# Loading the last expert rows in one piece: 127-row transfers in place of 112 rows plus a separate strip, and the gate's bias loaded into its weight tile

## The chip, the core and the metric

The kernel runs on one core of one Trainium2 chip. The metric is the device time in microseconds (us). Before the change the median of three runs is 1047.91 us (1047.71 to 1048.02). Faster, unchanged and slower are told against that.

## The reference

The block is a "macaron" layer on x of shape (4, 2048, 256), all in float32: a mixture-of-experts feed-forward at half weight, a three-neighbour attention, and the same feed-forward again.

```python
def ffn(x, We, be, Wg, bg):                     # We (8, 256, 256), be (8, 256), Wg (256, 8), bg (8,)
    x_flat = x.reshape(-1, 256)
    gates = softmax(x_flat @ Wg + bg)
    topk_gates, topk_idx = top_k(gates, 2)
    topk_gates = topk_gates / sum(topk_gates, axis=1, keepdims=True)
    expert_out = einsum('nd,edo->neo', x_flat, We) + be
    return sum(take(expert_out, topk_idx) * topk_gates[:, :, None], axis=1)

def attn(x, Wp, bp, Wq, bq, Wk, bk, Wv, bv, Wo, bo):      # 16 heads of 16
    xp = x @ Wp.T + bp
    q, k, v = (xp @ Wq.T + bq) * 16 ** -0.5, xp @ Wk.T + bk, xp @ Wv.T + bv
    # each position attends to its left neighbour, itself and its right one, around the sequence
    return softmax(q . k[neighbours]) . v[neighbours] @ Wo.T + bo

x = x + 0.5 * ffn(layernorm(x)); x = x + attn(layernorm(x)); x = x + 0.5 * ffn(layernorm(x))
```

## The kernel before, in words

The 8192 rows are cut into 64 tiles of 128 rows, taken two at a time as 32 pairs. One long software pipeline runs over steps s from -1 to 35: in step s one pair is in the first feed-forward, an earlier one in the attention, an earlier one still in the second feed-forward. Each engine has its own program, written out by hand in a fixed order, and semaphores tie them together. There is no scheduler. What stands first in an engine's list holds up all behind it.

Every expert is computed for every row. The products are done in three passes (high part by high part, low weight part, low row part: lines 958, 959, 960), so each weight tile is needed as a rounded copy (`we_hi`, ScalarE, line 501) and a remainder (`we_lo`, VectorE, line 801). The eight experts lie in four banks b of two experts, 512 columns each.

A bias costs no pass of its own. A normalised row sums to zero over its 256 values, so the last weight row may be subtracted from all others (lines 794 and 795); its place, partition 127 of the second half, is then free for the bias, and the rows' last value is set to 1. So `we_raw[:, 0]` holds rows 0 to 127 of each expert, `we_raw[0:127, 1]` holds rows 128 to 254, `we_raw[127, 1]` the bias `be`, and `we_last` is row 255 copied to all partitions. The gate's weights go the same way, in `wg_raw` and `wg_last`, but there its bias comes in through a zeroed tile `wg_bias`, added on line 810.

All weights come in at the start on SyncE's DMA queue (lines 227 to 244), in this order: the first pair of x (`x_in`), `be` (line 230), a strip of 15 rows of all experts (line 231), then for each bank b the broadcast last row (line 235), the first 128 rows (line 237) and 112 more rows (line 239), each 1 KB per row and expert; then the five 256x256 attention matrices (line 242) and the second pair of x (line 244). The bank's three transfers count on `we_loaded[b]`; the matrices Wq, Wk, Wv, Wo on `w_loaded`. ScalarE's queue brings the gate's weights (lines 417 to 420).

In the first step (`first_body` of each engine) VectorE waits for `wg_loaded`, then for `be_loaded`, then per bank for `we_loaded[b]` (`we_set_step`). TensorE does transposes, gate logits, the products of banks 0 and 1 (`ffn_step`), then `wT_step` (line 1069), which waits for `w_loaded` at 64, `wo_step`, the products of banks 2 and 3, and the product of the attention's weights (`wqkv_step`, lines 1092 and 1095). Everything later follows from there.

Later SyncE copies 31-row pieces between partitions (lines 255 and 257, `moved_qk`, `moved_v`, `moved_x1_bo`), and at the end it stores four 31-row pieces of the result (line 267).

Of the kernel before, what the change touches and what calls it, by code (L numbers as in the profile page):

```python
# [22 lines left out]
B, S, D, H, E = 4, 2048, 256, 16, 8  # L23
DH = D // H
PART = 128
TILES = B * S // PART
ROWS = S // TILES
KB = D // PART
# [6 lines left out]
LAST = D - 1  # L35
# [43 lines left out]
def build(nc, x, Wp, bp, Wq, bq, Wk, bk, Wv, bv, Wo, bo, We, be, Wg, bg, out):  # L79
    f32, f32r, u32 = mybir.dt.float32, mybir.dt.float32r, mybir.dt.uint32  # L80
    ACT, ALU, AX = mybir.ActivationFunctionType, mybir.AluOpType, mybir.AxisListType
# [7 lines left out]
    with ExitStack() as ctx:  # L89
        def sb(name, shape, dt=f32):  # L90
            return ctx.enter_context(nc.sbuf_tensor(name, shape, dt))
# [17 lines left out]
        wg_last = sb("wg_last", [PART, E])  # L109
# [16 lines left out]
        w_raw = sb("w_raw", [PART, 5, KB, D])  # L126
        we_last = sb("we_last", [PART, E * D])
        wT, wp = sb("wT", [PART, KB, 3 * D]), sb("wp", [PART, KB, D])
        wg_raw, wg_bias = sb("wg_raw", [PART, KB, E]), sb("wg_bias", [PART, E])

        x_in = sb("x_in", [PART, 4, 2, D])
        stats = sb("stats", [PART, 3, 2, 6])
# [92 lines left out]
        @block.sync  # L225
        def _(sp):
            sp.dma_start(x_in[:, 0, :, :], x_tiles[:, 0:2, :]).then_inc(x_loaded[0], 16)

            most_rows = 7 * (PART // 8)
            sp.dma_start(we_raw[PART - 1:PART, 1, :], be.rearrange("(o e) n -> o (e n)", o=1)).then_inc(be_loaded, 16)  # L230
            sp.dma_start(we_raw[most_rows:PART - 1, 1, :].rearrange("p (e n) -> p e n", e=E),
                         We[:, PART + most_rows:LAST, :].rearrange("e p n -> p e n")).then_inc(be_loaded, 16)
            for b in range(4):
                at, experts = slice(b * BANK, (b + 1) * BANK), slice(2 * b, 2 * b + 2)
                sp.dma_start(we_last[:, at].rearrange("p (e n) -> p e n", e=2),
                             We[experts, LAST, :].partition_broadcast(PART)).then_inc(we_loaded[b], 16)
                sp.dma_start(we_raw[:, 0, at].rearrange("p (e n) -> p e n", e=2),
                             We[experts, 0:PART, :].rearrange("e p n -> p e n")).then_inc(we_loaded[b], 16)
                sp.dma_start(we_raw[0:most_rows, 1, at].rearrange("p (e n) -> p e n", e=2),
                             We[experts, PART:PART + most_rows, :].rearrange("e p n -> p e n")).then_inc(we_loaded[b], 16)  # L240
            for w, W in ((4, Wp), (0, Wq), (1, Wk), (2, Wv), (3, Wo)):
                sp.dma_start(w_raw[:, w, :, :], W.rearrange("(k p) n -> p k n", p=PART)).then_inc(
                    w_loaded if w < 4 else wp_loaded, 16)
# [45 lines left out]

        @block.gpsimd  # L290
        def _(pool):
            nc.gpsimd.memset(wg_bias[:], 0.0)
            nc.gpsimd.memset(ident[:], 0.0).then_inc(ident_set, 1)
            pool.wait_ge(ident_set, 1)
            nc.gpsimd.affine_select(out=ident[:], in_=ident[:], compare_op=ALU.not_equal, fill=1.0, base=0,
# [118 lines left out]
        @block.scalar  # L414
        def _(act):

            act.dma_start(wg_raw[:], Wg.rearrange("(k p) e -> p k e", p=PART)).then_inc(wg_loaded, 16)
            act.dma_start(wg_last[:], Wg[LAST, :].partition_broadcast(PART)).then_inc(wg_loaded, 16)
            act.wait_ge(ident_set, 1)
            act.dma_start(wg_bias[PART - 1:PART, :], bg.rearrange("(o e) -> o e", o=1)).then_inc(wg_loaded, 16)  # L420

            def hi_step(i, n):
                act.wait_ge(T_done[i], n.times(1, 1))
# [77 lines left out]
                nc.scalar.copy(we_hi[:, :, b * BANK:(b + 1) * BANK], we_raw[:, :, b * BANK:(b + 1) * BANK]).then_inc(we_hi_done, 1)  # L501

            def first_body(s):
                act.wait_ge(wg_set, 2)
                act.wait_ge(consts_set, 1)
                for f in range(NF):
                    last = nc.scalar.copy(wg[:, f, :, f, 0].bitcast(f32r), wg_raw[:])
                last.then_inc(wg_hi_done, 1)
                we_hi_step(0)
                hi_step(TA, s + 1)  # L510
                flat_step(s + 1)
                we_hi_step(1)
                second_step(s + 1, gates_of(s))
                we_hi_step(2)
                we_hi_step(3)
                act.wait_ge(wT_done, 1)
                for w, bank in enumerate((mix_bank[0], mix_bank[1], tr_bank[0])):
                    nc.scalar.copy(wT[:, :, w * D:(w + 1) * D], bank[:, :].rearrange("p (k n) -> p k n", k=KB)).then_inc(wT_copied, 1)
                scale_step(FFN1, s + 1, 0, (0,))
                act.wait_ge(wo_done, 1)  # L520
                nc.scalar.copy(wo_hi[:], tr_bank[1][:, :].rearrange("p (k n) -> p k n", k=KB)).then_inc(wo_hi_done, 1)
                normalise_step(LN1, s + 2)
                for k in range(KB):
                    act.wait_ge(wqkv_done, k + 1)
                    nc.scalar.copy(wqkv_hi[:, k, 0:2 * D], mix_bank[k][:, :])
                    nc.scalar.copy(wqkv_hi[:, k, 2 * D:3 * D], tr_bank[k][:, 0:D]).then_inc(wqkv_hi_done, 1)
# [87 lines left out]
        def _(dve):  # L614
# [188 lines left out]
            def first_body(s):  # L803
                dve.wait_ge(consts_set, 1)
                stats_step(LN1, s + 1)
                dve.wait_ge(wg_loaded, 16 * 3)
                nc.vector.tensor_tensor(wg_raw[:], wg_raw[:], wg_last[:].unsqueeze(1).to_broadcast([PART, KB, E]),
                                        ALU.subtract).then_inc(wg_set, 1)
                dve.wait_ge(wg_set, 1)
                nc.vector.tensor_tensor(wg_raw[:, 1, :], wg_raw[:, 1, :], wg_bias[:], ALU.add).then_inc(wg_set, 1)  # L810
                dve.wait_ge(be_loaded, 32)
                we_set_step(0)
                dve.wait_ge(wg_hi_done, 1)
                for f in range(NF):
# [401 lines left out]
```

## Time and profile before

| what | value |
|---|---|
| time, median of 3 (lowest to highest) | 1047.91 us (1047.71 to 1048.02) |
| the profiled execution: its own time | 1047.91 us |
| its span, first to last instruction | 1046.1 us |
| TensorE matmul busy | 1003.8 us (96%) |
| VectorE busy | 868.5 us (83%) |
| GpSimd busy | 634.6 us (61%) |
| ScalarE busy | 464.8 us (44%) |
| mean granted TensorE clock | 0.993 |
| DMA packets, data | 14029, 23.51 MB |

The profile is one execution. Its engines are PE (TensorE matmuls), PEld (TensorE weight loads), DVE (VectorE), ACT (ScalarE), POOL (GpSimd); SPq, ACTq and POOLq are the queues in which SyncE, ScalarE and GpSimd issue transfers. A DMA share of 1.00 means that all 16 DMA engines move data; one alone is 1/16, or 0.0625. A number such as L239 is a line of the kernel before. The busy shares are means over a thousand microseconds of steady work; the change acts in the first 25.

### The profile page before, as it was taken

To read this page: it belongs to the slowest core of one execution; us is meant where nothing else is said; L and a number is where in the kernel's file an instruction comes from. 1 tells how busy PE (TensorE), PEld (TensorE's weight loads), DVE (VectorE), ACT (ScalarE), POOL (GpSimd) and SP (SyncE) were. 2 spreads that over 40 slices of the span, in tenths; PEclk is the share of its full clock that TensorE was granted. 3 is DMA by queue.
4 is the path that set the end of the run, shared out by engine and by line. 5 is a ranking of instruction groups with operands and counts; after the bars stand their busy time and mean duration, and the time that the engine had idled before them with its cause. 6 is when DMAs were issued, how large, how long until landed. Compare 5 with 4: busy or idle time off the path is not lost.

```text
span 1046.1 us, 16806 instructions
## 1 busy us (share of the span) xinstructions
PE 1003.8 (96%) x5102; PEld 824.2 (79%) x5102; DVE 868.5 (83%) x2324; ACT 464.8 (44%) x1052; POOL 634.6 (61%) x892
## 2 busy tenths in 40 slices
PE   4999899999999999999999999999999999999885
PEld 3687688888888888888888888888888888887664
DVE  5559978898888898888889888888988888888783
ACT  3454444444444444444444444444444444444331
POOL 2566566766666666666676666667666666654343
PEclk9999999999999999999999999999999999999997
DMA  7001000000000000000000000000000000000000
GB/s 196 21 29 43 1 21 21 21 21 2 20 22 21 21 21 18 5 21 21 22 20 21 14 8 21 21 21 21 21 9 13 21 22 21 11 11 1 20 12 21
DMA packets 14029, 23.51 MB, mean 22 GB/s; under 512 B 2790, under 2 KB 7390, under 8 KB 13938
## 3 DMA queue, kind: packets, MB, share of 16 engines
q1 hardware_dynamic: 10433, 14.42, 4.2%
q0 software_dynamic: 3088, 8.00, 2.7%
q8 instruction: 41, 0.67, 0.3%
q14 instruction: 49, 0.40, 0.1%
q10 hardware_dynamic: 418, 0.01, 0.0%
HBM read 12.99 MB, written 8.39 MB: 20 GB/s over the span
## 4 chain that ended last, share of the span: by engine, by line
PE 86%; DVE 8%; issue 2%; POOL 1%; ACT 1%; DMA 1%; SPq 0%; POOLq 0%; ACTq 0%; DVEq 0%
PE ffn_bank L958 20%; PE ffn_bank L960 20%; PE ffn_bank L959 20%; PE tr_bank L995 5%; PE mix_bank L958 4%; PE mix_bank L959 4%; PE mix_bank L960 4%; PE tr_bank L1010 3%; PE tr_bank L958 1%; PE tr_bank L960 1%; PE tr_bank L959 1%; DVE chain_sum L701 1%; PE tr_bank L1017 1%; DVE stats L626 1%; DVE score L733 1%
## 5 line engine op out<-in xcount | busy, mean ns | idle before, releaser
L958 PE MATMUL ffn_bank<-we_hi,T_hi 128*128 128x512 f32 x1024 | 409.8, 400 | 7.2 <-DVE chain_sum L701 6.1
L960 PE MATMUL ffn_bank<-we_hi,T_lo 128*128 128x512 f32 x1024 | 400.8, 391 | 0.0
L959 PE MATMUL ffn_bank<-we_lo,T_hi 128*128 128x512 f32 x1024 | 400.5, 391 | 0.0
L465 ACT ACTIVATE we_raw<-ffn_bank,gate 128x256 f32<-128x256 f32 x512 | 210.4, 470 | 186.6 <-PE ffn_bank L960 172.8
L332 POOL TENSOR_TENSOR chain_sum<-chain_sum,we_raw 128x512 f32<-128x512 f32 x128 | 166.2, 1298 | 198.3 <-DVE chain_sum L701 198.0
L958 PEld LDWEIGHTS ffn_bank<-we_hi,T_hi 128*128 128x128 f32 x1024 | 193.0, 189 | 51.6 <-DVE chain_sum L701 11.8
L960 PEld LDWEIGHTS ffn_bank<-we_hi,T_lo 128*128 128x128 f32 x1024 | 192.8, 188 | 42.1
L959 PEld LDWEIGHTS ffn_bank<-we_lo,T_hi 128*128 128x128 f32 x1024 | 193.4, 189 | 35.3
L701 DVE SCALAR_TENSOR_TENSOR chain_sum<-ffn_bank,gate,we_raw 128x256 f32<-128x256 f32 x256 | 111.2, 474 | 44.3 <-ACT we_raw L465 35.9
L701 DVE SCALAR_TENSOR_TENSOR chain_sum<-ffn_bank,gate,chain_sum 128x256 f32<-128x256 f32 x256 | 111.2, 475 | 19.6 <-PE ffn_bank L960 19.6
L320 POOL TENSOR_TENSOR var_eps<-mean_var,eps 128x2 f32<-128x2 f32 x96 | 27.8, 289 | 161.1 <-DVE mean_var L629 161.1
L431 ACT CAST T_hi<-tr_bank 128x512 fp32r<-128x512 f32 x128 | 72.4, 597 | 101.0 <-PE tr_bank L995 101.0
L449 ACT ACTIVATE normed<-x,shift,rstd 128x255 f32<-128x255 f32 x128 | 69.7, 594 | 69.4 <-POOL shift L325 69.3
L958 PE MATMUL mix_bank<-wqkv_hi,T_hi 128*128 128x512 f32 (+1 forms) x256 | 90.4, 353 | 1.0 <-DVE T_lo L634 1.0
L634 DVE TENSOR_TENSOR T_lo<-tr_bank,T_hi 128x512 fp32r<-128x512 f32 x128 | 84.7, 682 | 7.3 <-ACT T_hi L431 7.1
L959 PE MATMUL mix_bank<-wqkv_lo,T_hi 128*128 128x512 f32 (+1 forms) x256 | 86.7, 339 | 0.0
L960 PE MATMUL mix_bank<-wqkv_hi,T_lo 128*128 128x512 f32 (+1 forms) x256 | 86.6, 338 | 0.0
L375 POOL DMA_INDIRECT x_in<-in_L_attn_x,x_row x60 | 70.6, 1176 | 13.8 <-issue 13.8
L323 POOL TENSOR_TENSOR rstd<-var_eps,minus_half 128x2 f32<-128x2 f32 x96 | 71.1, 741 | 0.0
L765 DVE TENSOR_TENSOR prod<-v,prob 128x512 f32<-128x512 f32 (+1 forms) x112 | 61.3, 604 | 0.1
L995 PE MATMUL tr_bank<-ident,normed 128*128 128x128 f32 x384 | 53.0, 274 | 8.5 <-ACT normed L449 8.5
L346 POOL TENSOR_TENSOR x<-pool_sum,chain_sum 128x256 f32<-128x256 f32 x64 | 56.4, 882 | 5.0
(112 smaller groups left out, 1465.5 us busy)
## 6 DMA issues: line engine op xcount, KB each, us to landing
out_x<-y SPq DMA_DIRECT2D x31, 256.0 KB, 2.0
we_last<-in_L_ffn_We SPq DMA_DIRECT2D x4, 256.0 KB, 6.1
we_raw<-in_L_ffn_We SPq DMA_DIRECT2D x4, 256.0 KB, 6.5
x_in<-in_L_attn_x,x_row POOLq DMA_INDIRECT x60, 3.2
we_raw<-in_L_ffn_We SPq DMA_DIRECT2D x4, 224.0 KB, 7.5
x_in<-in_L_attn_x SPq DMA_DIRECT2D x2, 256.0 KB, 5.3
moved_qk<-qk SPq DMA_DIRECT2D x4, 124.0 KB
w_raw<-in_L_attn_Wp SPq DMA_DIRECT2D x1, 256.0 KB, 8.6
```

The costliest lines, as they stand in the source:

```text
L323: nc.gpsimd.tensor_tensor(rstd[:, ln], var_eps[:, ln], minus_half[:], ALU.pow).then_inc(done, 1)
L332: nc.gpsimd.tensor_tensor(chain_sum[:, f, t], chain_sum[:, f, t], scaled[:, f, t, 1], ALU.add).then_inc(done, 1)
L375: nc.gpsimd.indirect_dma_start(out=x_in[:, n.const % 4, t, :], out_offset=None, in_=x_rows[:, :], in_offset=bass.IndirectOffsetOnAxis(ap=x ...
L431: nc.scalar.copy(halves(i, n)[0][:].rearrange("p t k n -> p (t k n)"), t_bank[i][:, :]).then_inc(hi_done[i], 1)
L449: nc.scalar.activation(normed[:, ln, t, 0:LAST], source[:, t, 0:LAST], ACT.Identity, scale=rstd[:, ln, t:t + 1], bias=shift[:, ln, t:t + 1 ...
L465: last = nc.scalar.activation(scaled[:, f, t, half, j], ffn_bank[b][:, j * D:(j + 1) * D], ACT.Copy, scale=gate[:, 2 * f + t, e:e + 1])
L634: nc.vector.tensor_tensor(lo[:].rearrange("p t k n -> p (t k n)"), t_bank[i][:, :], hi[:].rearrange("p t k n -> p (t k n)").bitcast(f32), ...
L701: nc.vector.scalar_tensor_tensor(out=chain_sum[:, f, t, j], in0=ffn_bank[b][:, j * D:(j + 1) * D], scalar=gate[:, 2 * f + t, e:e + 1], in1 ...
L958: nc.tensor.matmul(dest, hi[:, t, k, :], w_hi_[:, k, c0:c1], start=(first and k == 0), stop=False, skip_group_check=not first)
L959: nc.tensor.matmul(dest, hi[:, t, k, :], w_lo_[:, k, c0:c1], start=False, stop=False, skip_group_check=not first)
L960: last = nc.tensor.matmul(dest, lo[:, t, k, :], w_hi_[:, k, c0:c1], start=False, stop=(k == KB - 1), skip_group_check=not first)
L995: last = nc.tensor.transpose(t_bank[i][:, at:at + PART], source[:, t, k * PART:(k + 1) * PART], ident[:])
```

## The change

The strip of 15 rows on line 231 goes, and the bank transfers of line 239 take 127 rows in place of 112. The gate's weights come in three pieces and a broadcast: 128 rows, 127 rows, and the bias straight into partition 127. `wg_bias`, its memset on GpSimd, ScalarE's wait for it and the add on line 810 go; the subtraction of line 807 becomes two, over 128 and 127 partitions. The semaphore counts follow.

```diff
@@ SyncE
-            most_rows = 7 * (PART // 8)
             sp.dma_start(we_raw[PART - 1:PART, 1, :], be.rearrange("(o e) n -> o (e n)", o=1)).then_inc(be_loaded, 16)
-            sp.dma_start(we_raw[most_rows:PART - 1, 1, :].rearrange("p (e n) -> p e n", e=E),
-                         We[:, PART + most_rows:LAST, :].rearrange("e p n -> p e n")).then_inc(be_loaded, 16)
...
-                sp.dma_start(we_raw[0:most_rows, 1, at].rearrange("p (e n) -> p e n", e=2),
-                             We[experts, PART:PART + most_rows, :].rearrange("e p n -> p e n")).then_inc(we_loaded[b], 16)
+                sp.dma_start(we_raw[0:PART - 1, 1, at].rearrange("p (e n) -> p e n", e=2),
+                             We[experts, PART:LAST, :].rearrange("e p n -> p e n")).then_inc(we_loaded[b], 16)
@@ GpSimd
-            nc.gpsimd.memset(wg_bias[:], 0.0)
@@ ScalarE
-            act.dma_start(wg_raw[:], Wg.rearrange("(k p) e -> p k e", p=PART)).then_inc(wg_loaded, 16)
+            act.dma_start(wg_raw[:, 0, :], Wg[0:PART, :]).then_inc(wg_loaded, 16)
+            act.dma_start(wg_raw[0:PART - 1, 1, :], Wg[PART:LAST, :]).then_inc(wg_loaded, 16)
+            act.dma_start(wg_raw[PART - 1:PART, 1, :], bg.rearrange("(o e) -> o e", o=1)).then_inc(wg_loaded, 16)
             act.dma_start(wg_last[:], Wg[LAST, :].partition_broadcast(PART)).then_inc(wg_loaded, 16)
-            act.wait_ge(ident_set, 1)
-            act.dma_start(wg_bias[PART - 1:PART, :], bg.rearrange("(o e) -> o e", o=1)).then_inc(wg_loaded, 16)
...
-                act.wait_ge(wg_set, 2)
+                act.wait_ge(wg_set, 1)
@@ VectorE
-                dve.wait_ge(wg_loaded, 16 * 3)
-                nc.vector.tensor_tensor(wg_raw[:], wg_raw[:], wg_last[:].unsqueeze(1).to_broadcast([PART, KB, E]),
+                dve.wait_ge(wg_loaded, 16 * 4)
+                nc.vector.tensor_tensor(wg_raw[:, 0, :], wg_raw[:, 0, :], wg_last[:], ALU.subtract)
+                nc.vector.tensor_tensor(wg_raw[0:PART - 1, 1, :], wg_raw[0:PART - 1, 1, :], wg_last[0:PART - 1, :],
                                         ALU.subtract).then_inc(wg_set, 1)
-                dve.wait_ge(wg_set, 1)
-                nc.vector.tensor_tensor(wg_raw[:, 1, :], wg_raw[:, 1, :], wg_bias[:], ALU.add).then_inc(wg_set, 1)
-                dve.wait_ge(be_loaded, 32)
+                dve.wait_ge(be_loaded, 16)
```

SyncE's queue at the start of the program, before the change: the order of the first transfers with their shapes (partitions x experts x columns).

```order
L227 DMA x_in<-in_L_attn_x 128x512
L230 DMA we_raw<-in_L_ffn_be 1x2048
L231 DMA we_raw<-in_L_ffn_We 15x8x256
L235 DMA we_last<-in_L_ffn_We 128x2x256
L237 DMA we_raw<-in_L_ffn_We 128x2x256
L239 DMA we_raw<-in_L_ffn_We 112x2x256
```

The same place with the change (lines 231, 233 and 235 are now the three transfers of a bank).

```order
L227 DMA x_in<-in_L_attn_x 128x512
L228 DMA we_raw<-in_L_ffn_be 1x2048
L231 DMA we_last<-in_L_ffn_We 128x2x256
L233 DMA we_raw<-in_L_ffn_We 128x2x256
L235 DMA we_raw<-in_L_ffn_We 127x2x256
```

One transfer fewer stands ahead of bank 0, and the third transfer of each of the four banks has 127 leading rows where it had 112. The attention's matrices and the second pair of x still stand behind all of them. The piece that SyncE copies later keeps its shape; beside it the single-row copy is cut into 16:

```order
L255 DMA moved_qk<-qk 31x1024
L257 DMA moved_qk<-qk 1x16x64
```

## Rows read from the trace of the kernel before

**Rows 1.** The page: span, busy in 40 slices, chain by engine.
```profile
span 1046.1 us, 16806 instructions
PE   4999899999999999999999999999999999999885
PE 86%; DVE 8%; issue 2%; POOL 1%; ACT 1%; DMA 1%; SPq 0%; POOLq 0%; ACTq 0%; DVEq 0%
```

**Rows 2.** Timeline of PE and PEld, start: start us, us, what [idle before <-releaser].
```profile
8.12 1.08 PE L995 MATMUL tr_bank<-ident,normed 128*128 128x128 f32 x4 [8.12 <-ACT normed L449]
...
16.86 0.63 PE L959 MATMUL ffn_bank<-we_lo,T_hi 128*128 128x512 f32 x1
...
18.84 0.39 PE L958 MATMUL ffn_bank<-we_hi,T_hi 128*128 128x512 f32 x1
...
20.48 1.10 PE L1069 MATMUL mix_bank<-ident,w_raw 128*128 128x128 f32 x8 [0.79 <-DMA w_raw<-in_L_attn_Wo]
...
21.41 0.60 PE L1069 MATMUL tr_bank<-ident,w_raw 128*128 128x128 f32 x4
...
24.83 0.19 PEld L958 LDWEIGHTS ffn_bank<-we_hi,T_hi 128*128 128x128 f32 x1 [1.43 <-DVE we_lo L801]
24.83 0.50 PE L958 MATMUL ffn_bank<-we_hi,T_hi 128*128 128x512 f32 x1 [1.00 <-DVE we_lo L801]
```

**Rows 3.** Timeline of DVE, start.
```profile
4.38 0.75 DVE L626 BATCH_NORM_STATS2 stats<-x_in 128x6 f32<-128x256 f32 x2 [4.38 <-DMA x_in<-in_L_attn_x]
...
5.68 0.18 DVE L807 TENSOR_TENSOR wg_raw<-wg_raw,wg_last 128x16 f32<-128x16 f32 x1 [0.27 <-DMA wg_bias<-in_L_ffn_bg]
...
5.90 0.19 DVE L810 TENSOR_TENSOR wg_raw<-wg_raw,wg_bias 128x8 f32<-128x8 f32 x1
...
9.43 0.69 DVE L794 TENSOR_TENSOR we_raw<-we_raw,we_last 128x512 f32<-128x512 f32 x1 [3.34 <-DMA we_raw<-in_L_ffn_We]
...
17.60 0.69 DVE L794 TENSOR_TENSOR we_raw<-we_raw,we_last 128x512 f32<-128x512 f32 x1
...
21.14 0.69 DVE L794 TENSOR_TENSOR we_raw<-we_raw,we_last 128x512 f32<-128x512 f32 x1
```

**Rows 4.** Windows: us, busy of each engine, PEclk, DMA share, GB/s.
```profile
4.00:20.00 16.00, 7.16 (x22) 4.63 (x22) 10.12 (x32) 5.38 (x10) 4.50 (x10) 1.00 1.04 291
...
70.00:79.00 9.00, 9.00 (x49) 7.36 (x47) 6.00 (x27) 4.33 (x10) 5.11 (x11) 1.00 0.07 26
1042.00:1045.00 3.00, 0.00 (x0) 0.00 (x0) 0.00 (x0) 0.00 (x0) 0.00 (x0) 0.50 0.07 24
```

**Rows 5.** DMA issues that run in the window 70 to 79 us.
```profile
moved_v<-v SPq DMA_DIRECT2D x2, 62.0 KB
```

**Rows 6.** DMA packets, 1042 to 1045 us; then packets 1039 to 1045.2, and its issues.
```profile
DMA packets 73, 0.07 MB, mean 24 GB/s; under 512 B 2, under 2 KB 73, under 8 KB 73
...
DMA packets 135, 0.13 MB, mean 21 GB/s; under 512 B 8, under 2 KB 135, under 8 KB 135
...
out_x<-y SPq DMA_DIRECT2D x2, 31.0 KB
```

**Rows 7.** Timeline of SyncE's queue: the start, then 62.70 to 68.86 us.
```profile
1.57 0.34 SPq L231 DMA_DIRECT2D we_raw<-in_L_ffn_We  x1
...
13.06 0.82 SPq L242 DMA_DIRECT2D w_raw<-in_L_attn_Wo  x1
...
62.70 0.60 SPq L255 DMA_DIRECT2D moved_qk<-qk  x1
63.34 4.83 SPq L257 DMA_DIRECT2D moved_qk<-qk  x1
```

**Rows 8.** DMA, window 2 to 6 us: packets, and ScalarE's queue (q10).
```profile
DMA packets 1096, 0.78 MB, mean 195 GB/s; under 512 B 464, under 2 KB 984, under 8 KB 1095
...
q10 hardware_dynamic: 418, 0.01, 5.8%
```

**Rows 9.** DMA, window 4 to 20 us: GB/s in 40 slices, GpSimd's queue (q0).
```profile
GB/s 131 123 179 289 284 256 230 276 289 346 348 297 300 271 320 328 307 305 316 236 226 314 291 305 309 296 295 271 336 341 315 297 333 389 384 384 407 374 213 136
...
q0 software_dynamic: 208, 0.14, 3.8%
```

More of the change, by code:

```diff
@@ L128, in build @@
         wT, wp = sb("wT", [PART, KB, 3 * D]), sb("wp", [PART, KB, D])
-        wg_raw, wg_bias = sb("wg_raw", [PART, KB, E]), sb("wg_bias", [PART, E])
+        wg_raw = sb("wg_raw", [PART, KB, E])
         x_in = sb("x_in", [PART, 4, 2, D])
```

## The prediction

> **What bounds the kernel now.** I read the page first: TensorE is busy in nine or more tenths of nearly every slice, and it holds 86% of the chain that ended last [rows 1]. The exception is the first slice, a 4. The steady part has the same instructions before and after, so a change to the loads can act in two ways only: through the length of the start, which moves everything behind it, or not at all. In the start I read the timeline of TensorE and VectorE for who waits. VectorE stands 3.34 us at 9.43 for the last transfer of bank 0 [rows 3]. After that the banks go by at VectorE's and ScalarE's own pace, until TensorE reaches the attention matrices at 20.48, for which it waits 0.79 us on the transfer of Wo [rows 2]. So the start is already close to its transfers: all 16 DMA engines are busy from 4 to 20 us (share 1.04, 291 GB/s) [rows 4]. There is next to no cover for a load that gets longer.
>
> **What a row count does to a transfer.** The third transfer of a bank moves 254 pieces of 1 KB (127 rows, 2 experts) in place of 224. By bytes that is nothing: the strip's 120 pieces are gone and 4 x 30 come back. The question is over how many of the 16 engines a transfer of 127 rows is spread. The trace has two stretches in which only transfers of another odd, prime row count run: the 31-row copies on line 255, and the 31-row stores on line 267. From 70 to 79 us the DMA share is 0.07 at 26 GB/s, from 1042 to 1045 us it is 0.07 at 24 GB/s [rows 4, 5, 6]. One engine of 16 is 0.0625. The first queue is not starved either: SyncE is held 4.83 us in the issue of one row, behind four 31-row copies that it has already handed over, where an issue takes 0.60 [rows 7]. So a 31-row transfer runs on one engine, one row after the other, while 15 stand idle. In the loads before the change (128, 112 and 15 rows) the share is 1.04, so those are spread.
>
> The Trainium skill states the rule for this ("DMA: Bandwidth & Descriptors", section "Why a DMA increments its semaphore by 16 and not by 1"): the number of engines is the largest one up to 16 that divides the slowest dimension of both sides, and it names 127 partitions as a case that gets one. By that rule the trace agrees for 31 rows (share 0.07); no run so far shows 127.
>
> I take it that 127, prime too, goes to one engine, and since SyncE's transfers start on the same low engine each time (the 31-row copies follow each other without overlap at 26 GB/s), all four share it.
>
> **The sum.** I follow that one engine. Its ring is served in order, and the transfers behind a bank have pieces on it too.
> - Pieces of 1 KB: per bank 16 of the broadcast row, 16 of the first half, 254 of the second, 286 in all; four banks make 1144, and the five matrices add 5 x 256 / 16 = 80. Together 1224.
> - Duration of one piece on an engine alone: from 1042 to 1045 us 73 packets, 2 of them small, so 71 of 1 KB in 3.00 us, 42.3 ns [rows 6]. These are stores; for loads from memory the trace has only the crowded stretch: 291 GB/s over 16 engines is 18.2 GB/s each, 56 ns a piece; its best slice, 407 GB/s, gives 25.4 GB/s, 40 ns [rows 4, 9]. The ends are 40 and 56 ns. I take 42.3, because 15 idle engines leave the memory uncrowded, and the best slice shows that a load can go that fast. 1224 x 42.3 ns = 51.8 us.
> - Other work on that engine: the gate's transfers have 127 + 8 + 8 + 1 = 144 small pieces there. 418 small packets took 5.8% of 16 engines in 4 us, 3.7 us, or 8.9 ns each [rows 8]: 1.3 us. GpSimd's queue took 3.8% of 16 us on each engine [rows 9]: 0.6 us. In 1039 to 1045.2 us the 127 pieces of the stores should have needed 5.4 us and had 6.2 [rows 6]: 0.8 us for stalls.
> - Start: the first x landed at 4.38 [rows 3]; with the bias row behind it (8 KB, 0.3 us) and its landing delay taken off, bank 0 begins there at about 4.2 us. Landing of the last piece: 0.3 us, estimated.
> - So the four matrices of `w_loaded` are in at 4.2 + 51.8 + 1.3 + 0.6 + 0.8 + 0.3 = 59.0 us, where TensorE had them at 20.48 [rows 2]. That is 38.5 us later. SyncE will be held in its issues for most of it; it issued Wo at 13.06 [rows 7], and has nothing else to do then.
>
> Bank 0 by the same count is in at 4.2 + 286 x 0.0423 + 1.3 = 17.6 us (9.43 before), and the next ones about 12 us apart (12.1), the fourth at about 55. Each is processed by VectorE, ScalarE and TensorE while the next one loads; that work fits into 12 us (the third and fourth bank's subtractions began 3.54 us apart before, at 17.60 and 21.14 [rows 3]), so it is hidden and only the end of the queue counts.
>
> **What changes behind the wait.** Bank 3's weights will be ready when TensorE comes to them, so its wait of 1.00 us (1.43 with the weight load's) at 24.83 goes [rows 2]. Against that, TensorE will have stood idle for some 20 us. At the start, after idling, its 128x512 matmuls took 0.63 us (the lower level, 1.2 GHz) and four transposes 1.08; later 0.39 (2.4 GHz) and 0.60 [rows 2], with a granted share of 1.00 throughout [rows 4]. If it comes back at the lower level, the 16 transposes alone cost (1.08 - 0.60) x 4 = 1.9 us more, against between nothing and some 3 us with the next bank's matmuls. I take 1.6. Net +0.3 us, with ends of -1.4 and +3.
>
> **The small edits.** One issue of 0.34 us goes from SyncE's queue ahead of bank 0 [rows 7]; an issue there is worth nothing where the engine's ring is the bound. ScalarE's wait for `ident`, GpSimd's memset and the add of 0.19 us [rows 3] go, a subtraction comes. The gate's 127 rows share the slow engine too: 1.1 us if alone (127 x 8.9 ns), 6.5 us if each piece alternates with one of 1 KB. VectorE waits for them ahead of bank 0, and then for bank 0 until 17.6, so either is hidden; if bank 0 came at 9.43 as before, up to some 4 us would show in VectorE's first wait. The second pair of x stands behind the matrices, a few packets more, and its first reader on VectorE comes behind the first chain of products. All this I put at 0.
>
> Sum: 1046.1 + 38.5 + 0.3 = 1084.9 us of span; the profiled execution took 1047.91, 1.8 more than its span, and it is itself the median of the runs. That gives 1086.7, and I say 1087 us.
>
> A second figure of the Trainium skill, on the same page ("Specifications"), is some 27 GiB/s for one engine. By it the 1224 pieces would need an estimated 43 us and the kernel some 1078 us; the rows show at most 26 GB/s for an engine that is alone, so the sum goes by them.
>
> **The rivals.**
> - *A. The 127 rows are spread as 128 are.* Then the bytes are those of before, the queue is one issue shorter, and the wait at 9.43 ends 0.3 to 0.4 us sooner: 1047.91 - 0.4 = 1047.5 us, no difference that can be measured, and not slower. For it: the single-row copy is cut into 16 parts by the program, so shapes can be rearranged on the way; 127 x 2 pieces could be too. Against it: the 31-row copies were not, and the order of instructions shows 127 leading as it shows 31. It decides if the DMA share stays near 1 in the first 20 us.
> - *B. One engine, but slower, as loads go in a crowd.* 56 ns a piece: 68.5 us in place of 51.8, so 16.7 more, 1104 us. For it: no lone engine that reads from memory is in the trace. Against it: the 407 GB/s slice. Between the two, 47 to 50 ns would give 1093 to 1096.
> - *C. Two engines, one for each expert.* Per engine 4 x (32 + 127) + 80 = 716 pieces, 30.3 us; the matrices at 37.5 us, 17 later: 1065 us. For it: the transfer's second dimension is 2. Against it: nothing in the trace splits so.
>
> **How the numbers follow.** One engine near 42 ns has 0.78, B and what lies toward it 0.12, C 0.04, A 0.06. The range goes from 1081 (40 ns a piece takes off 2.8, and a gain rather than a loss behind the wait 1.7, and small pieces at the least) to 1098 (some 51 ns). It leaves out A, C and the far end of B. A measurement of this kernel tells about 0.2%, 2 us, from no change. Slower by more: 0.94. Within: 0.05, all of it A. Faster: 0.01.
>
> **What would show it.** In the profile after: a DMA share of 0.07 at 24 to 26 GB/s from about 5 to 56 us, after a first burst; bank 0's subtraction on VectorE at about 17.6 and the others 12 us apart; the issues of the third transfer of a bank on SyncE held for some 10 us; TensorE waiting on the attention's matrices until about 59; behind that the same pattern, 38 to 39 us later throughout, and the same busy times. The prediction is wrong if the share stays near 1 in the first 20 us (A), at two engines' worth, 0.13 (C), if the rate of the lone engine is 18 GB/s (B), or if the start is longer as said and the end is not, which would mean slack in the pipeline that I have not seen.

## The result, and the profile after

The changed kernel takes 1084.73 us (median of 4 runs, 1083.58 to 1086.07), against 1047.81 for the kernel before in the same comparison. The ratio is 1.0355, with a 95% interval of 1.0338 to 1.0373: slower by 36.9 us. The profiled execution took 1085.55 us, its span is 1083.7, 37.6 more than the span before [rows 1].

First the page of the kernel after: span, TensorE's busy time and share, its busy tenths in 40 slices, GB/s moved in the same slices, and the chain by engine.

```profile
span 1083.7 us, 16805 instructions
PE 1007.0 (93%) x5102; PEld 827.0 (76%) x5102; DVE 868.4 (80%) x2324; ACT 464.8 (43%) x1052; POOL 634.2 (59%) x891
...
PE   1189999999999999999999999999999999999875
...
GB/s 88 93 19 30 36 14 21 20 20 16 7 20 21 21 20 20 20 21 3 19 21 20 20 21 20 21 16 6 21 20 21 20 20 20 11 11 1 11 19 21
...
PE 83%; DVE 7%; SPq 5%; issue 2%; POOL 1%; DMA 1%; ACT 0%; POOLq 0%; ACTq 0%; DVEq 0%
```

VectorE's and ScalarE's busy times are those of before, within 0.2 us, and TensorE's is 3 us longer. What has changed is two slices at the start, 1 and 1 where there was one 4 [rows 1], and SyncE's queue in the chain with 5%, where it had 0. The megabytes are the same (23.51).

VectorE's first instruction, which waits for x, its subtraction for the gate, and its first subtraction for each of the four banks, from the timeline of the kernel after (start us, us, instruction, idle time before it and what ended that). They answer to rows 3.

```profile
3.56 0.75 DVE L621 BATCH_NORM_STATS2 stats<-x_in 128x6 f32<-128x256 f32 x2 [3.56 <-DMA x_in<-in_L_attn_x]
...
8.23 0.17 DVE L802 TENSOR_TENSOR wg_raw<-wg_raw,wg_last 128x8 f32<-128x8 f32 x1 [3.63 <-DMA wg_last<-in_L_ffn_Wg]
...
17.42 0.69 DVE L789 TENSOR_TENSOR we_raw<-we_raw,we_last 128x512 f32<-128x512 f32 x1 [8.95 <-DMA we_raw<-in_L_ffn_We]
...
29.47 0.69 DVE L789 TENSOR_TENSOR we_raw<-we_raw,we_last 128x512 f32<-128x512 f32 x1 [7.34 <-DMA we_raw<-in_L_ffn_We]
...
41.63 0.69 DVE L789 TENSOR_TENSOR we_raw<-we_raw,we_last 128x512 f32<-128x512 f32 x1 [8.53 <-DMA we_raw<-in_L_ffn_We]
...
53.81 0.69 DVE L789 TENSOR_TENSOR we_raw<-we_raw,we_last 128x512 f32<-128x512 f32 x1 [8.55 <-DMA we_raw<-in_L_ffn_We]
```

Each bank now has to be waited for, and they come 12.05, 12.16 and 12.18 us apart; divided by 286 pieces that is 42.1 to 42.6 ns a piece. Next, two stretches of the windows view (columns as in rows 4), and after them the DMA's busy tenths and GB/s in 40 slices from 4 to 56 us.

```profile
15.00:24.00 9.00, 2.40 (x8) 1.64 (x9) 3.29 (x6) 1.89 (x3) 0.00 (x0) 1.00 0.07 25
28.00:36.00 8.00, 2.84 (x6) 1.82 (x6) 3.47 (x12) 1.15 (x2) 0.00 (x0) 1.00 0.07 24
```

```profile
DMA  8101134830000000470000000572000000487981
GB/s 244 47 23 26 57 87 119 199 132 24 24 24 24 24 24 28 151 264 32 24 24 24 24 24 24 151 228 71 24 24 24 24 24 24 121 299 254 292 258 54
```

Share 0.07 at 24 to 25 GB/s is one engine of 16, as in the 31-row transfers of rows 4. The bursts between, to 264 GB/s, are the other 15 engines: they fetch a bank's two 128-row transfers and then stand idle again. They do so every 12 us because SyncE is held in between, as its timeline shows:

```profile
2.91 8.76 SPq L231 DMA_DIRECT2D we_last<-in_L_ffn_We  x1
...
13.46 10.63 SPq L231 DMA_DIRECT2D we_last<-in_L_ffn_We  x1
...
25.55 10.64 SPq L231 DMA_DIRECT2D we_last<-in_L_ffn_We  x1
...
37.55 10.72 SPq L238 DMA_DIRECT2D w_raw<-in_L_attn_Wp  x1
```

And TensorE in the same kernel, at the place where it takes up the attention's matrices:

```profile
57.17 1.97 PE L1063 MATMUL mix_bank<-ident,w_raw 128*128 128x128 f32 x8 [21.09 <-DMA w_raw<-in_L_attn_Wo]
58.93 1.06 PE L1063 MATMUL tr_bank<-ident,w_raw 128*128 128x128 f32 x4
...
63.96 1.88 PE L1086 MATMUL mix_bank<-wT,wp 128*128 128x512 f32 x4
```

The product of the attention's weights in the kernel before, its first and its second half:

```profile
26.33 1.88 PE L1092 MATMUL mix_bank<-wT,wp 128*128 128x512 f32 x4
...
28.91 1.88 PE L1092 MATMUL mix_bank<-wT,wp 128*128 128x512 f32 x4
```

The transposes start 36.7 us later than in rows 2 (20.48), and the product of the attention's weights 37.6 us later (63.96 for 26.33). From there to the end of the span are 1019.8 us in both kernels. So all of the loss is made ahead of 64 us, none behind, and none comes back.

### The profile page after: what moved, and what is told of

It reads as the page before. It is cut to its first block, busy times and chain, and to the rows that moved or that the text cites. A ratio compares the mean times of both kernels' runs of the same rounds, so it can differ in the third digit from the quotient of the medians.

```text
span 1083.7 us, 16805 instructions
## 1 busy us (share of the span) xinstructions
PE 1007.0 (93%) x5102; PEld 827.0 (76%) x5102; DVE 868.4 (80%) x2324; ACT 464.8 (43%) x1052; POOL 634.2 (59%) x891
## 2 busy tenths in 40 slices
DMA packets 13954, 23.51 MB, mean 22 GB/s; under 512 B 2715, under 2 KB 7315, under 8 KB 13863
## 4 chain that ended last, share of the span: by engine, by line
PE 83%; DVE 7%; SPq 5%; issue 2%; POOL 1%; DMA 1%; ACT 0%; POOLq 0%; ACTq 0%; DVEq 0%
PE ffn_bank L952 20%; PE ffn_bank L954 19%; PE ffn_bank L953 19%; PE tr_bank L989 5%; PE mix_bank L952 4%; PE mix_bank L954 4%; PE mix_bank L953 4%; SPq L231 3%; PE tr_bank L1004 3%; PE tr_bank L952 1%; PE tr_bank L953 1%; PE tr_bank L954 1%; SPq L238 1%; DVE chain_sum L696 1%; PE tr_bank L1011 1%
```

## The experiments

### Which half of the change costs

`we_only` has the expert part alone (127-row banks, no strip), `gate_only` the gate part alone.

```diff
@@ we_only, against the kernel before
-            most_rows = 7 * (PART // 8)
+            most_rows = PART - 1
...
-            sp.dma_start(we_raw[most_rows:PART - 1, 1, :].rearrange("p (e n) -> p e n", e=E),
-                         We[:, PART + most_rows:LAST, :].rearrange("e p n -> p e n")).then_inc(be_loaded, 16)
...
-                dve.wait_ge(be_loaded, 32)
+                dve.wait_ge(be_loaded, 16)
@@ gate_only, against the kernel after: the same three edits undone
```

> The kernel before with the expert part of the change alone: bank transfers of 127 rows, no strip of 15 rows; the gate's weights as before. Theory (one DMA engine carries all 127-row pieces, 254 per bank at 42.3 ns): the matrices land some 36 to 37 us later than before, the whole kernel takes 1084 to 1085 us, all of the loss. Rival (the gate's 127 small pieces on that engine, or VectorE's later gate step, carry part of it): at least 3 us less, 1081 or below.

> The kernel after with the 15-row strip and the 112-row transfers put back, so only the gate's part of the change stands. Theory: the gate's weights land a little later (8 us where they landed at 5.7), still ahead of bank 0 at 9.4, so 1047.8 us within 1. Rival (it is late for VectorE's first step, or the removed wait and add count): a difference of 1 to 3 us either way, with VectorE's first subtraction of bank 0 moved by it.

Measured: `we_only` 1084.03 us (ratio 1.0351, 1.0335 to 1.0367), `gate_only` 1046.84 us (ratio 0.9993, 0.9984 to 1.0002). The expert part is all of the loss. The gate part makes no difference that can be told. But it has used up its cover, as the timeline of VectorE in `gate_only` shows:

```profile
8.93 0.17 DVE L805 TENSOR_TENSOR wg_raw<-wg_raw,wg_last 128x8 f32<-128x8 f32 x1 [3.40 <-DMA wg_last<-in_L_ffn_Wg]
9.01 0.16 DVE L806 TENSOR_TENSOR wg_raw<-wg_raw,wg_last 127x8 f32<-127x8 f32 x1
9.09 0.68 DVE L792 TENSOR_TENSOR we_raw<-we_raw,we_last 128x512 f32<-128x512 f32 x1
```

The gate's weights come at 8.93 us where they came at 5.68 [rows 3], and bank 0 follows with no wait at all. A loss of 3 us in that transfer is paid for by a wait of 3.34 us that stood behind it.

### How the number of engines follows from the row count

The kernel before with other row counts in the banks; the strip takes the rest of the 127. The edit is that of `rows126`; `rows124` and `rows122` have 124 and 122 in the same place.

```diff
-            most_rows = 7 * (PART // 8)
+            most_rows = 126
```

> The kernel before with banks of 126 rows and a strip of one row of all experts. Theory (126 = 14 x 9, so 14 engines of 18 pieces): per engine 4 x (32 + 18) + 80 + 1 = 281 pieces against 272 before: the matrices at most 0.5 us later, 1047.8 us within 1. Rival (anything but a multiple of 16 falls on one engine): 1084.

> The kernel before with banks of 124 rows and a strip of 3. Theory (the number of engines is the largest up to 16 that divides the row count, so 4): per engine 4 x (32 + 62) + 80 + 8 = 464 pieces of 42.3 ns, 19.6 us, matrices in at about 24, some 3.5 us later; bank 3's wait goes (1.4), so the kernel takes about 1050 us (1049 to 1052). Rival (every row count that is no multiple of 16 goes to one engine): 1084. Rival (bytes alone): 1047.8.

> The kernel before with banks of 122 rows and a strip of 5. Theory (122 = 2 x 61, so 2 engines): per engine 4 x (32 + 122) + 80 + 8 = 704 pieces of 42.3 ns, 29.8 us, matrices in at about 34, the kernel at about 1061.5 us (1060 to 1064). Rival (one engine for anything but a multiple of 16): 1084. Rival (bytes alone): 1047.8.

| bank rows | largest divisor up to 16 | median us | ratio (95%) | matrices taken up at |
|---|---|---|---|---|
| 112 (before) | 16 | 1047.6 | 1 | 20.48 |
| 126 | 14 | 1047.01 | 0.9992 (0.9983 to 1.0002) | 19.30 |
| 124 | 4 | 1055.50 | 1.0075 (1.0060 to 1.0091) | 27.89 |
| 122 | 2 | 1062.93 | 1.0151 (1.0135 to 1.0167) | 36.34 |
| 127 (`we_only`) | 1 | 1084.03 | 1.0351 (1.0335 to 1.0367) | 57.62 |

(Medians of before were 1047.44 for the rows 124, 122 and 127, and 1047.6 for 126.) 126 rows cost nothing though 126 is no multiple of 16, and one row more costs 37 us. That rules out "anything but a multiple of 16 goes to one engine" as well as "only the bytes count", and also "the largest power of two that divides the count", which is 2 for 126 as for 122. That it is 14 engines, and not somewhat fewer or all 16, no row shows. The matrices came 1.2 us sooner with 126 rows than before, where up to 0.5 us later was expected; why is open. The DMA share of `rows122`, in a stretch without a burst, is two engines' worth:

```profile
DMA  5873311475994111114979711111137794111111
GB/s 147 273 196 99 108 50 49 134 238 142 336 296 96 53 48 51 46 50 92 176 150 326 251 60 48 48 48 48 48 106 239 189 306 157 58 50 48 48 48 48
```

These are the slices from 4 to 28 us. 48 GB/s is twice 24. The banks of `rows122` came 6.5 to 6.8 us apart, 42 to 44 ns for each of 154 pieces. The time was in its range; the matrices came 2.3 us later than worked out, and most of that was there with bank 0 (13.06, where the count gives 11). `rows124` comes down to 92 to 99 GB/s, four times 24, in the same slices:

```profile
GB/s 126 230 143 147 242 347 294 153 136 99 149 260 139 240 379 184 106 96 167 280 201 331 152 94 96 164 338 357 331 248 275 297 275 324 191 96 97 92 77 38
```

But `rows124` was 5 us slower than worked out, and outside the range stated for it. Here its first subtractions of banks 2 and 3, TensorE's start on the matrices, and the window in which bank 3 comes in:

```profile
19.67 0.69 DVE L794 TENSOR_TENSOR we_raw<-we_raw,we_last 128x512 f32<-128x512 f32 x1 [0.20 <-DMA we_raw<-in_L_ffn_We]
...
24.81 0.69 DVE L794 TENSOR_TENSOR we_raw<-we_raw,we_last 128x512 f32<-128x512 f32 x1 [1.52 <-DMA we_raw<-in_L_ffn_We]
...
27.89 1.97 PE L1069 MATMUL mix_bank<-ident,w_raw 128*128 128x128 f32 x8 [5.44 <-DMA w_raw<-in_L_attn_Wo]
```

```profile
20.00:24.00 4.00, 2.45 (x6) 1.34 (x5) 3.06 (x9) 1.04 (x1) 0.00 (x0) 1.00 1.07 302
```

5.14 us for 94 pieces is 55 ns each, not 42.3. In that window all 16 engines run (share 1.07, 302 GB/s, 18.9 GB/s each, which is 54 ns a piece): the other twelve are fetching the matrices. I had priced every piece on a slow engine as if it were alone. With 254 of a bank's 286 pieces lone ones that holds, with 62 of 94 it does not. Bank 0 tells the same: it was there at 11.21, about 2.7 us later than by my count, but 1.8 later than in rows 3 (9.43), where the start is crowded too; the 48 extra pieces alone are 2.0. So the matrices came 3.9 us later than forecast (27.89 for 24.0). Another 2.5 us are behind them: 7.04 us to the product of the attention's weights (34.93), where I had counted 4.5, without the lower clock level that the idling brings (below). No run took the crowd away by itself, so this is read from the windows, not tested, and it is not all of it: in the kernel after the other engines fetch the matrices too before bank 3 is in (254 to 299 GB/s from 49.5 to 54.7 us, busy tenths 7 to 9), and its 286 pieces still came at 42.6 ns each. How much crowding it takes to slow a piece is open.

### Whether the pieces add up

`bank3_127` has 127 rows in bank 3 only.

```diff
-            sp.dma_start(we_raw[most_rows:PART - 1, 1, :].rearrange("p (e n) -> p e n", e=E),
-                         We[:, PART + most_rows:LAST, :].rearrange("e p n -> p e n")).then_inc(be_loaded, 16)
+            sp.dma_start(we_raw[most_rows:PART - 1, 1, 0:3 * BANK].rearrange("p (e n) -> p e n", e=6),
+                         We[0:6, PART + most_rows:LAST, :].rearrange("e p n -> p e n")).then_inc(be_loaded, 16)
...
-                sp.dma_start(we_raw[0:most_rows, 1, at].rearrange("p (e n) -> p e n", e=2),
-                             We[experts, PART:PART + most_rows, :].rearrange("e p n -> p e n")).then_inc(we_loaded[b], 16)
+                rows = PART - 1 if b == 3 else most_rows
+                sp.dma_start(we_raw[0:rows, 1, at].rearrange("p (e n) -> p e n", e=2),
+                             We[experts, PART:PART + rows, :].rearrange("e p n -> p e n")).then_inc(we_loaded[b], 16)
```

> The kernel before with 127 rows in bank 3 alone; the strip of 15 rows covers experts 0 to 5, banks 0 to 2 keep 112 rows. Theory (pieces add up on one engine): 238 more pieces of 42.3 ns than before on it, 10.1 us, less 1.4 for the wait on bank 3's weights and plus about 1 for TensorE's lower clock after idling: about 1057 us (1055.5 to 1059). Rival (the delay comes from SyncE being held in its issues, which happens only when a further 127-row transfer follows): under 1052.

Measured: 1055.55 us, ratio 1.0080 (1.0064 to 1.0097), at the lower end of the range, and not the rival. Matrices at 28.57, the product of the attention's weights at 35.46, 9.1 us later than before. Four such banks give 37.6, or 9.4 each. A single transfer with nothing like it behind it costs its full share.

### Whether the queue or the engine is the bound

`act_queue` is the kernel after with bank 1's third transfer issued by ScalarE.

```diff
-                sp.dma_start(we_raw[0:PART - 1, 1, at].rearrange("p (e n) -> p e n", e=2),
-                             We[experts, PART:LAST, :].rearrange("e p n -> p e n")).then_inc(we_loaded[b], 16)
+                if b != 1:
+                    sp.dma_start(we_raw[0:PART - 1, 1, at].rearrange("p (e n) -> p e n", e=2),
+                                 We[experts, PART:LAST, :].rearrange("e p n -> p e n")).then_inc(we_loaded[b], 16)
...
+            act.dma_start(we_raw[0:PART - 1, 1, BANK:2 * BANK].rearrange("p (e n) -> p e n", e=2),
+                          We[2:4, PART:LAST, :].rearrange("e p n -> p e n")).then_inc(we_loaded[1], 16)
```

> The kernel after with bank 1's 127-row transfer issued by ScalarE, so that the four are on two queues. Theory (the DMA engine is the bound, and both queues use the same one for 127 rows): bank 0 lands later, since its pieces take turns with bank 1's, the matrices land at the same time as in the kernel after, 1084.7 us within 1.5. Rival (each queue's ring is the bound): 254 x 42.3 ns = 10.7 us sooner, 1074 us.

Measured: 1085.0 us, ratio 1.0363 (1.0346 to 1.0380). The banks arrive in another pattern, but the end is the same:

```profile
26.46 0.69 DVE L792 TENSOR_TENSOR we_raw<-we_raw,we_last 128x512 f32<-128x512 f32 x1 [17.47 <-DMA we_raw<-in_L_ffn_We]
...
31.09 0.68 DVE L792 TENSOR_TENSOR we_raw<-we_raw,we_last 128x512 f32<-128x512 f32 x1
...
57.58 1.97 PE L1066 MATMUL mix_bank<-ident,w_raw 128*128 128x128 f32 x8 [20.82 <-DMA w_raw<-in_L_attn_Wo]
```

Bank 0 came 9 us later than in the kernel after, and the matrices within about 0.4 us of when they came there. In between, with a 127-row transfer unfinished on each of the two queues, the window shows the share and the rate of one engine:

```profile
12.00:16.00 4.00, 0.00 (x0) 0.00 (x0) 0.00 (x0) 0.00 (x0) 0.00 (x0) 1.00 0.07 24
```

So a second queue helps nothing: both put a 127-row transfer on the same engine.

`pool_queue` issues all four from GpSimd instead, on the queue that the profile lists as software_dynamic (q0, as in rows 9); SyncE's and ScalarE's are hardware_dynamic (q1, q10).

```diff
-                sp.dma_start(we_raw[0:PART - 1, 1, at].rearrange("p (e n) -> p e n", e=2),
-                             We[experts, PART:LAST, :].rearrange("e p n -> p e n")).then_inc(we_loaded[b], 16)
...
             nc.gpsimd.memset(minus_half[:], -0.5).then_inc(consts_set, 1)
+            for b in range(4):
+                at, experts = slice(b * BANK, (b + 1) * BANK), slice(2 * b, 2 * b + 2)
+                pool.dma_start(we_raw[0:PART - 1, 1, at].rearrange("p (e n) -> p e n", e=2),
+                               We[experts, PART:LAST, :].rearrange("e p n -> p e n")).then_inc(we_pooled[b], 16)
```

> The kernel after with all four 127-row transfers issued by GpSimd ahead of its first normalisation. Theory: descriptors written by GpSimd are spread over all engines whatever the row count (the 128-row ones were, here 127 is open), so 1048 to 1050 us, with a DMA share near 1 in the first 20 us. Rival (one engine there too): 1084 or more.

Measured: 1062.48 us, ratio 1.0150 (1.0133 to 1.0167). Both expectations missed. Four views of it: GpSimd's time by group (busy us, mean ns), the window from 4 to 20 us, two lines of the timeline, and the DMA packets and GpSimd's queue (q0) from 20 to 24 us.

```profile
L304 POOL DMA_DIRECT2D we_raw<-in_L_ffn_We x4 | 14.7, 3682 | 0.0
```

```profile
4.00:20.00 16.00, 0.31 (x2) 0.34 (x3) 0.82 (x6) 2.08 (x5) 14.33 (x8) 1.00 1.10 235
```

```profile
17.12 0.21 POOL L318 TENSOR_TENSOR var_eps<-mean_var,eps 128x2 f32<-128x2 f32 x1
...
24.31 0.69 DVE L793 TENSOR_TENSOR we_raw<-we_raw,we_last 128x512 f32<-128x512 f32 x1 [14.70 <-DMA we_raw<-in_L_ffn_We]
```

```profile
DMA packets 1242, 0.34 MB, mean 84 GB/s; under 512 B 1128, under 2 KB 1172, under 8 KB 1242
...
q0 software_dynamic: 1186, 0.28, 129.9%
```

The spread is there. The share of 1.10 alone doesn't show it, since SyncE's 128-row transfers run in that window too; but from 20 to 24 us nearly all is GpSimd's, and 0.28 MB in 4 us is 70 GB/s, which a lone engine did not reach in any run. But GpSimd spends 3.7 us on each issue, its first normalisation step begins at 17.12, and bank 0 is in at 24.31, 15 us after that of rows 3. So the row count's cost was taken away and another, of another kind, put in its place. What holds bank 0 back until 24 us, when its transfer was issued first, is shown in part: 1128 of the 1242 packets from 20 to 24 us are smaller than 512 B, so the engines are busy throughout with few bytes. Where these packets come from is open.

### What the idling costs TensorE

`warm` and `warm90` are the kernel after with 80 or 90 further matmuls in the wait; their result is overwritten. The edit is that of `warm`.

```diff
+                for _ in range(80):
+                    nc.tensor.matmul(mix_bank[0][:, :], T_hi[TA][0][:, 0, 0, :], we_hi[:, 0, 0:BANK], start=True, stop=True)
                 pe.wait_ge(w_loaded, 16 * 4)
```

> The kernel after with 80 extra 128x512 matmuls on TensorE ahead of its wait for the attention's matrices, whose result is overwritten. They fill most of the 21 us in which it stands idle. Theory (behind the wait 0.9 us were lost net: the wait on bank 3's weights gone, about 2 to 2.5 us lost to the lower clock level): the transposes on the matrices start at the same 57.2 us but take 272 ns each, and the kernel is 1.5 to 2.5 us faster than after, 1082.5 to 1083. Rival (the clock level is not what costs there): 1084.7, or later if the extra matmuls run past the landing.

> The kernel after with 90 extra 128x512 matmuls (80 in the run named warm, which left TensorE 2.5 us idle before the matrices landed, and found it at the lower level again: 1.06 us for four transposes). 90 run until about 56.9 us. Theory (idling costs the clock level): with next to no idle time the four transposes take 0.60 us, the product of the attention's weights starts at about 61.9 to 62.5 instead of 63.3, and the kernel takes about 1081.5 to 1082.3 us. Rival (the level after the wait does not hang on idling): transposes at 1.06 us, 1082.7.

Measured: `warm` 1082.74 us (1081.25 to 1082.89), `warm90` 1083.59 (1082.40 to 1083.92), after 1084.73. The times of the three lie too close together to be told apart with four runs each, for a reason given below; the traces are plain. First `warm`, its 21 last extra matmuls ending at 54.6, and its transposes; then the transposes of `warm90`.

```profile
49.66 4.92 PE L1060 MATMUL mix_bank<-we_hi,T_hi 128*128 128x512 f32 x21
57.09 1.89 PE L1065 MATMUL mix_bank<-ident,w_raw 128*128 128x128 f32 x8 [2.50 <-DMA w_raw<-in_L_attn_Wo]
58.76 1.06 PE L1065 MATMUL tr_bank<-ident,w_raw 128*128 128x128 f32 x4
...
63.33 1.88 PE L1088 MATMUL mix_bank<-wT,wp 128*128 128x512 f32 x4
```

```profile
57.07 1.09 PE L1065 MATMUL mix_bank<-ident,w_raw 128*128 128x128 f32 x8 [0.35 <-DMA w_raw<-in_L_attn_Wo]
58.00 0.60 PE L1065 MATMUL tr_bank<-ident,w_raw 128*128 128x128 f32 x4
...
61.64 1.88 PE L1088 MATMUL mix_bank<-wT,wp 128*128 128x512 f32 x4
```

With 2.50 us of idle time in front, the four transposes took 1.06 us, the lower level (1.2 GHz); with 0.35 us in front 0.60, the upper one (2.4 GHz). So `warm` took the time that was expected of it, but not by the expected way: its transposes were to be short, and they were not. `warm90` is the reverse: the transposes are short and the product comes at 61.64, somewhat sooner than expected, but its time of 1083.59 lies above the range of 1081.5 to 1082.3. The reading below therefore rests on the two traces, not on the times. From the arrival of the matrices to the product it is 6.79 us in the kernel after (57.17 to 63.96) and 4.57 in `warm90` (57.07 to 61.64): the idling costs 2.2 us.

### Is there a better start

`better` changes the order in the first step: VectorE subtracts for bank b+1 ahead of bank b's remainder, and TensorE does bank 2 ahead of the transposes. `best` has VectorE's new order and the 126 rows, with TensorE's order as before.

```diff
+                we_set_step(1)
                 we_lo_step(0)
-                we_set_step(1)
                 gate_step(s + 1, gates_of(s), 0)
+                we_set_step(2)
                 we_lo_step(1)
-                we_set_step(2)
...
@@ TensorE, better alone
-                ffn_step(FFN1, s + 1, s + 1, 0, range(0, 2))
+                ffn_step(FFN1, s + 1, s + 1, 0, range(0, 3))
                 wT_step()
                 wo_step(s)
-                ffn_step(FFN1, s + 1, s + 1, 0, range(2, 4))
+                ffn_step(FFN1, s + 1, s + 1, 0, range(3, 4))
```

> The kernel before with another order in the first step: VectorE subtracts the last row from bank b+1 before it forms the remainder of bank b, so that it works while ScalarE rounds; TensorE does bank 2's products ahead of the transposes of the attention's matrices. Theory (the start is bound by the banks' chain of VectorE and ScalarE, 3.5 us a bank, up to the product of the attention's weights at 26.3 us): that product starts 1.5 to 2.2 us sooner and the kernel takes 1045.6 to 1046.3. Rival (the loads are late for the new order, Wo lands at 20.4 and the banks too): under 0.5 us gained, 1047.5.

> The kernel before with banks of 126 rows (14 engines), a strip of one row, and VectorE's order in the first step as in the run named better (subtraction for bank b+1 ahead of the remainder of bank b); TensorE's order is that of the kernel before. Theory (in the run named better VectorE was through with bank 3 1.4 us sooner, and TensorE's new order gave that away): the product of the attention's weights starts at 24.3 to 25.0 us instead of 26.3, the kernel takes 1045.5 to 1046.3 us, 0.12 to 0.2% faster than before. Rival (what is gained in the start is lost again in the fill of the pipeline): 1047.5.

Measured: `better` 1048.87 us, ratio 1.0011 (1.0002 to 1.0020): slightly slower, which neither the theory nor the rival had. VectorE was through sooner, but the transposes moved from 20.48 to 23.20, the copies of their result behind them, and the product started at 26.33, exactly where it had. The second half of the product starts 0.65 us later than in the kernel before (28.91), 0.39 us of it a wait for VectorE:

```profile
29.56 1.98 PE L1092 MATMUL mix_bank<-wT,wp 128*128 128x512 f32 x4 [0.39 <-DVE wo_lo L836]
```

That is half of the 1.27 us between the two medians; the other half is not traced. `best` 1045.74 us, ratio 0.9987 (0.9978 to 0.9996), time and product as expected. It is just past what can be told, and the only kernel here whose interval lies wholly below 1. It changes two things at once; of the 2.0 us by which its product is sooner, the 126 rows alone give 0.8 (25.56 in `rows126`). Its TensorE:

```profile
19.73 1.10 PE L1069 MATMUL mix_bank<-ident,w_raw 128*128 128x128 f32 x8 [0.39 <-DMA w_raw<-in_L_attn_Wo]
...
24.30 1.88 PE L1092 MATMUL mix_bank<-wT,wp 128*128 128x512 f32 x4
```

The product starts 2.0 us sooner (26.33 in the kernel before) and the median is 1.7 us lower.

## Why the prediction was right, and where it was off

1087 was forecast, 1084.73 measured; the range was 1081 to 1098, and slower had 0.94. The mechanism held. Of the 2.3 us that the forecast is too high, 1.2 are in the span (38.8 us longer forecast, 37.6 measured), and they are what is left of two misses of opposite sign, -1.8 in the loads and +0.6 behind the wait; the rest is mostly that the profiled execution took 0.8 us more than the median.

- *One engine for 127 rows.* Right. Share 0.07 at 25 GB/s in the kernel after; two and four engines' worth for 122 and 124 rows. The 31-row transfers of rows 4 to 6 were enough to see it.
- *The price of a piece, 42.3 ns, taken from stores.* Right for loads as well: 42.1 to 42.6 ns. The end at 56 ns (rival B) is near the 55 ns of `rows124`, not what a piece took here.
- *1224 pieces in one row.* Right. From the fourth bank (53.81) to the matrices (57.17) it took 3.36 us for 80 pieces, 42 ns each.
- *Start and small work.* Here a term was mis-sized. The matrices were forecast at 59.0 and came at 57.17. The first bank fitted (17.6 and 17.42), but partly by luck: x was there at 3.56, not 4.38, so the start of 4.2 was 0.8 us too late, and 17.42 less 12.1 for the pieces and 3.4 for the start leaves 1.9 us of other work where the count for bank 0 had 1.3. From bank 0 on, pieces at 42.1 to 42.6 ns leave room for no further term, so the 0.8 us for stalls and the 0.3 us for landing were not there, and the 0.6 us for GpSimd's transfers can only lie ahead of bank 0. No run shows these three one by one.
- *Behind the wait.* This term was mis-sized too. Forecast +0.3, measured +0.94 (5.85 us before, 6.79 after). Both parts were there. The gain was 1.28 us (5.85 less the 4.57 of `warm90`) where I had 1.3, and the loss to the lower level was 2.2 where I had 1.6.
- *The small edits at 0.* Right, by `gate_only`, but only by a cover of 3.34 us of which 3.25 was used.
- *What the profile would show.* The share does not stay at 0.07 from 5 to 56 us: it does so between bursts. I had not thought through that SyncE's hold keeps the other 15 engines from running ahead. It costs nothing here, since none of their work is late. Nor is it the issue of the 127-row transfer itself that is held, as I had it (0.33 to 1.02 us in the timeline), but the one behind it, for 8.76 to 10.72 us. And TensorE's busy time did not stay: it grew by 3.2 us.
- *Rivals.* A (spread as 128 are) would have been 1047.5, C (two engines) 1065; `rows122` is what C looks like, at 1062.93.

The Trainium skill's rule ("DMA: Bandwidth & Descriptors", section "Why a DMA increments its semaphore by 16 and not by 1") is borne out in four points: 127 rows as one engine's 24 to 25 GB/s, 122 as 48, 124 as 92 to 99, and 126 rows, for which it gives 14 engines, as no loss (0.9992). The same section of the Trainium skill has, as an exception, that some direct copies with software-written descriptors are cut into even shares of rows, which puts data of 127 rows on all 16 engines; `pool_queue` agrees as far as its 70 GB/s show more than one engine. The figure of the Trainium skill (same page, "Specifications") of some 27 GiB/s per engine, 29 GB/s, by which the estimate was 1078 us, was not reached: 1 KB pieces went at 24 to 25 GB/s.

## What to carry to other kernels

Look at the leading row count of a transfer before its bytes: here 126 rows and one more cost nothing, 127 at once 37 us, since the largest divisor up to 16 sets how many engines work, as the five row counts of the table show. A small transfer anywhere in the profile with the same kind of shape shows it, as a DMA share of 1/16 and a rate of 25 GB/s; its spacing per piece, times the pieces on the busiest engine, gives the time. That holds while few engines work, as here; with all 16 busy a piece took 55 ns for 42. Moving one of the transfers to ScalarE's queue did nothing, since it came to the same engine.

## What the runs showed of the hardware that I had not expected

- The issuing engine does not get far ahead of a slow transfer: SyncE is held at the first issue behind the 254 pieces, for 8.76 us and then 10.6 to 10.7 us each time, and the 15 other engines run dry meanwhile.
- One drop of the granted clock goes with two times of one kernel. In nine of the fourteen profiles there is a stretch, in the fill of the pipeline, in which the granted clock is 0.50; in five (`we_only`, `rows122`, `warm`, `better`, `best`) it is missing. Windows of the kernel before, then of `better`, which does not have it, then of the kernel after, which has it 37 us later:

```profile
128.00:131.00 3.00, 3.00 (x8) 2.31 (x7) 2.88 (x5) 0.52 (x2) 1.40 (x2) 0.50 0.00 0
```

```profile
128.00:131.00 3.00, 3.00 (x14) 2.46 (x15) 2.97 (x5) 1.09 (x2) 0.82 (x2) 1.00 0.00 0
```

```profile
164.50:167.50 3.00, 2.78 (x7) 2.20 (x8) 2.97 (x6) 1.09 (x2) 0.74 (x3) 0.50 0.00 0
```

From the start of the second half of the product of the attention's weights to the end of the span it is 1016.2 to 1017.4 us in the nine profiles with the drop (1017.2 in the kernel before, 28.91 to 1046.1, and 1017.2 in the kernel after, 66.54 to 1083.7), and 1015.1 to 1015.9 us in the five without it (1015.8 in `better`, 29.56 to 1045.4). The means differ by 1.5 us. So the drop goes with about 1.5 us, which is a good part of the spread of the runs of before (1046.06 to 1048.27), and that much of the differences between `after`, `warm` and `warm90` is chance: the profile of `warm` is without it, those of the other two are with it. The eleven times of `better` show the two groups plainly, five from 1047.2 to 1047.6 and six from 1048.7 to 1049.5. No run switched the drop on or off by itself. Of the 1.7 us of `best` it is the interval over 11 runs that speaks, not its one profile. What brings the drop on in one execution and not in the next is open.
- A granted clock of 1.00 in a window can mean that there is no record. The trace's first record of the clock begins at 61.82 us in the kernel after, and at 18.40 in the kernel before; ahead of it every window shows 1.00. TensorE's matmuls of 128x512 tell the level there: 0.55 us at 61.50 and 0.39 at 61.89, and in the kernel before 0.63 at 16.86 and 0.39 at 18.84 [rows 2]. So the "granted share of 1.00 throughout" of the prediction [rows 4] says nothing of the time before 18.40; the sum went by durations and does not change. Where there are records, they agree: in `warm` the four transposes of 1.06 us stand beside 0.54 from 57 to 60 us, in `warm90` those of 0.60 us beside 1.00.
